# A graph-attention layer on one core: the record buffer stored as 128 full strips, edge lists loaded in three pieces, the output copied in pieces of 1248 rows

## The chip, the cores and the metric

The kernel runs on one core of a Trainium2 chip. The engines of the core are TensorE (PE in the profile, with its weight loads as PEld), VectorE (DVE), ScalarE (ACT), GpSimd (POOL) and SyncE (SP). DMAs are issued here by SP, POOL and ACT, and the packets they are made of are moved by the core's 16 DMA engines. The metric is device time of one execution in microseconds (us), as the median of several runs.

## The reference, cut to what matters

The layer has 6250 nodes of 256 features and 100,000 edges, sorted by their destination. A layer norm is followed by a graph attention (GAT) over the edges and by a linear-attention mix, and then by a mixture of experts (8 experts, the best 2 of each token). What the change touches is the attention over the edges:

```python
h = h @ W_lin + b_lin
feat = (h @ W_gat).reshape(N, NUM_HEADS, OUT_DIM)
el = jnp.sum(feat * attn_l, axis=-1)
er = jnp.sum(feat * attn_r, axis=-1)
e = jax.nn.leaky_relu(el[src] + er[dst], 0.2)
m = jax.ops.segment_max(e, dst, num_segments=N)
e = jnp.exp(e - m[dst])
s = jax.ops.segment_sum(e, dst, num_segments=N)
a = e / s[dst]
msg = feat[src] * a[:, :, None]
out = jax.ops.segment_sum(msg, dst, num_segments=N)
```

and the last step, the whole result of 6250 x 256 float32 numbers.

## The kernel before, in words

The program is a row of stages, each a block in which every engine has its own list of instructions, and each block ends when all engines have ended theirs: `prepare`, `project`, `collect`, `scan`, `message`, `update`, `route`, `experts`.

The edge list is held as **strips**: edge number `p * 782 + c` lies in partition `p`, column `c`. 128 strips of 782 are 100,096 places (`ES`), so 127 strips are full and the last one holds 686 edges (`EL_LAST`). An edge list in HBM has only 100,000 entries. So each list is loaded by two DMAs, one of 127 partitions and one of a single partition (L509 and L510, L522 and L523, L863 to L869).

`collect` gathers `el[src]` for the edges. For 28 of 46 groups of columns POOL does it by 476 indirect DMAs (L531), after its own load of `src` (L522, L523); for the other 18 groups TensorE and DVE do it by one-hot products. TensorE and DVE also compute the linear attention in this stage and count the edges of each node; they first wait for `dst` (L556, L710), which SP loads.

`scan` finds each edge's segment maximum by scans along the strips. Its DVE list is one chain (`link`: each instruction waits for the one before). Its head sets where each node's first edge lies (`sidx`, L929) and the group table (L947); then DVE waits for the loads of `dst` and of `dst` shifted by one place (`ld`, L950). Beside it POOL scatters `er` of each node to the place of its first edge in HBM, with 49 indirect DMAs (L897). When they have landed (semaphore `sc`), SP loads the scattered rows into `er_of_edge` (L876), and DVE waits for that load at L1012 before it fills the values along the strips (L1014). At the end DVE finishes the scores in two halves of the columns, ACT takes the exponential of each half into `records` (L904), and SP stores the half to HBM as soon as it is there (L882 for the first 127 strips, L883 for the last one). A record is 10 numbers (8 weights, the destination, the source), 40 bytes; one half of one strip is 391 records, 3910 numbers in a row both in SBUF and in HBM. SP then waits until all stores have landed (L884), and that ends the stage.

`message` reads the records back in groups of 256 edges from HBM (L1083), gathers the feature rows of their sources with POOL (L1097) and sums them per node with TensorE. `experts` ends with a copy of the summed rows to the output, 5 DMAs of 1250 rows issued by POOL (L1575), and a wait for them.

The order in each list is as written in the code. DMAs that one engine issues are issued in that order.

Of the kernel before, what the change touches and what calls it, by code (L numbers as in the profile page):

```python
# [35 lines left out]
P = 128  # L36
N, D = 6250, 256
E = 100000
# [7 lines left out]
STRIP = -(-E // P)  # L46
ES = STRIP * P
EL_LAST = E - (P - 1) * STRIP
# [5 lines left out]
GE = GJ * P  # L54
NG = E // GE + NT
NG += -NG % 8
TABLE = NG + -NG % P
EROWS = E + GE + P * 2
GF = D + H
CH = 512  # L60
BLK = P
# [4 lines left out]
CT = 12  # L66
X_LOADS = (NT - 1) // CT + 1
assert (NT - 1) % CT == 0
OUT_ROWS = N // 5
BIG = 1.0e30  # L70
EPS = 1.0e-5
PAD_DST = 8191
# [44 lines left out]
def settle(eng, sem):  # L117


    eng.sem_inc(sem, 1)  # L120


def prime(k, queue, sems, n=1):
# [20 lines left out]
class Kernel:  # L144
    def __init__(self, nc, ins, out):
# [8 lines left out]
        self.fill_d = d("fill_rows", (ES + NP, H))  # L154
        self.edge_d = d("edge_rows", (EROWS, H + 2))
        self.table_d = d("group_table", (2, TABLE), I32)
# [10 lines left out]
    def sb(self, stack, name, shape, dt=F32):  # L167
        return stack.enter_context(self.nc.sbuf_tensor(self.unique(name), shape, dt))
# [252 lines left out]
def collect(k):  # L421
# [73 lines left out]
    with nc.Block() as block:  # L495
        @block.sync
        def _(sp):
            w3 = lambda a: a.rearrange("(k p) n -> p k n", p=P)
            sp.dma_start(wk[:, :, :], w3(ins["L0_mix_W_qk"][1])).then_inc(ld, 16)
            sp.dma_start(wq[:, :, :], w3(ins["L0_mix_W_qk"][0])).then_inc(ld, 16)  # L500
            sp.dma_start(wv[:, :, :], w3(ins["L0_mix_W_v"])).then_inc(ld, 16)
            with nc.allow_non_contiguous_dma("short bias columns"):
                for j, a in enumerate((ins["L0_mix_b_qk"][0], ins["L0_mix_b_qk"][1], ins["L0_mix_gamma"],
                                       ins["L0_mix_beta"])):
                    sp.dma_start(cols[:, j, :], a.rearrange("(k p) -> p k", p=P)).then_inc(ld, 16)
            sp.dma_start(bv[:, :], ins["L0_mix_b_v"].partition_broadcast(P)).then_inc(ld, 16)
            sp.dma_start(blin[:, :], ins["L0_gnn_b_lin"].partition_broadcast(P)).then_inc(ld, 16)
            sp.wait_ge(pad, 2)
            sp.dma_start(dst_i[0:P - 1, :], ins["dst"][0:(P - 1) * STRIP].rearrange("(p c) -> p c", c=STRIP)).then_inc(ld, 16)  # L509
            sp.dma_start(dst_i[P - 1:P, 0:EL_LAST], ins["dst"][(P - 1) * STRIP:E].rearrange("(p c) -> p c", p=1)).then_inc(ld, 16)  # L510

        @block.gpsimd
        def _(pool):
            link = Chain(pool, own_p)
            link(pool.memset(src[:, :], 0))
            pool.sem_inc(pad, 1)

            pool.memset(m49[:, :], -BIG).then_inc(m_s, 1)
            pool.wait_ge(m_s, 1)
            pool.affine_select(out=m49[:, :], in_=m49[:, :], compare_op=ALU.not_equal, fill=0.0,  # L520
                               base=0, pattern=[[-1, NT]], channel_multiplier=1).then_inc(m_s, 1)
            pool.dma_start(src[0:P - 1, :], ins["src"][0:(P - 1) * STRIP].rearrange("(p c) -> p c", c=STRIP)).then_inc(idx_done, 16)  # L522
            pool.dma_start(src[P - 1:P, 0:EL_LAST], ins["src"][(P - 1) * STRIP:E].rearrange("(p c) -> p c", p=1)).then_inc(idx_done, 16)  # L523
            pool.wait_ge(idx_done, 32)

            def gathers(s, b):
                pool.tensor_copy(idx[:, b, :], src[:, ds(s * COLS, COLS)]).then_inc(own_p, 1)
                pool.wait_ge(own_p, s + 2)
                settle(pool, k.passed)
                for c in range(COLS):  # L530
                    pool.indirect_dma_start(got[:, b, c, :], None, k.el_d[:, :],  # L531
                                            IndexOn(ap=idx[:, b, c:c + 1], axis=0)).then_inc(g_land[b], 16)

            def keep(s, b, n):
                pool.wait_ge(g_land[b], 16 * COLS * n)
                pool.tensor_copy(k.el_e[:, ds(s * COLS, COLS), :], got[:, b, :, :]).then_inc(kept, 1)
                pool.wait_ge(kept, s + 1)

            for b in range(2):
                gathers(b, b)  # L540
            with pool.Fori(1, GATHERED // 2) as i:
                for b in range(2):
                    keep(2 * i + b - 2, b, i)
                    gathers(2 * i + b, b)
            for b in range(2):
                keep(GATHERED - 2 + b, b, GATHERED // 2)

        @block.vector
        def _(dve):
# [3 lines left out]
            link(dve.memset(zf[:, :], 0.0))  # L553
            link(dve.memset(zb[:, :], 0.0))
            dve.sem_inc(z, 1)
            dve.wait_ge(ld, 16 * 11)  # L556

            link(dve.tensor_copy(iotab[:, :], k.iota[:, :]))
            link(dve.tensor_single_scalar(lo_i[:, :], dst_i[:, :], P - 1, ALU.bitwise_and))
# [65 lines left out]
                link(dve.tensor_tensor(k.w_lin[:, m, :], pk[m][:, 0:D], k.w_lin[:, m, :], ALU.add))  # L625
            link(dve.tensor_tensor(k.cb[:, :], px[:, 0:D], blin[:, :], ALU.add))

            dve.wait_ge(idx_done, 32)
            dve.wait_ge(m_s, 2)
            src_o = src[:, GATHERED * COLS:STRIP]  # L630
            link(dve.tensor_single_scalar(slo_i[:, :], src_o, P - 1, ALU.bitwise_and))
# [75 lines left out]

        @block.tensor
        def _(pe):
            pe.wait_ge(ld, 16 * 11)  # L710
            pe.wait_ge(z, 1)
            for c, w in chunks(pe):
                pe.wait_ge(kt_mx, c + 1)
# [107 lines left out]
def scan(k):  # L821
# [3 lines left out]
    nc, ins = k.nc, k.ins  # L825
    st = ExitStack()
    sb = lambda *a: k.sb(st, *a)
    R = H + 2
    prev, src = sb("dst_before", [P, STRIP], I32), sb("src_strips", [P, STRIP], I32)
    neg, negr, pcont, zero = (sb(n, [P, STRIP]) for n in ("run_starts", "run_ends_reversed", "run_from_before", "zero_strip"))  # L830
    run, fl = sb("running_max", [P, STRIP, H]), sb("er_of_edge", [P, STRIP, H])
    rec = sb("records", [P, STRIP, R])
    rev = rec[:, :, 0:H]
    tail = sb("tail_records", [P, (EROWS - E) // P, R])
    flip = sb("flip", [P, P])

    carry = [[sb(f"{n}{j}", s) for n, s in (("strip", [P, 2 * H]), ("stripT", [H, P]), ("lastT", [H, P]),
# [18 lines left out]
    body = (P - 1) * STRIP  # L856
    halves = ((0, STRIP // 2), (STRIP // 2, STRIP))
    with nc.Block() as block:
        @block.sync
        def _(sp):  # L860
            dst = ins["dst"]
            sp.wait_ge(pad, 1)
            sp.dma_start(k.dst_i[0:P - 1, :], dst[0:body].rearrange("(p c) -> p c", c=STRIP)).then_inc(ld, 16)  # L863
            sp.dma_start(k.dst_i[P - 1:P, 0:EL_LAST], dst[body:E].rearrange("(p c) -> p c", p=1)).then_inc(ld, 16)
            sp.dma_start(prev[0:1, 1:STRIP], dst[0:STRIP - 1].rearrange("(p c) -> p c", p=1)).then_inc(ld, 16)
            sp.dma_start(prev[1:P - 1, :], dst[STRIP - 1:body - 1].rearrange("(p c) -> p c", c=STRIP)).then_inc(ld, 16)
            sp.dma_start(prev[P - 1:P, 0:EL_LAST + 1], dst[body - 1:E].rearrange("(p c) -> p c", p=1)).then_inc(ld, 16)
            sp.dma_start(src[0:P - 1, :], ins["src"][0:body].rearrange("(p c) -> p c", c=STRIP)).then_inc(ld_e, 16)
            sp.dma_start(src[P - 1:P, 0:EL_LAST], ins["src"][body:E].rearrange("(p c) -> p c", p=1)).then_inc(ld_e, 16)  # L869
            sp.wait_ge(t_s, 2)  # L870
            with nc.allow_non_contiguous_dma("a small table, once"):
                for j in range(2):
                    sp.dma_start(k.table_d[j, :].rearrange("(c p) -> p c", p=P), table[:, j, :]).then_inc(stored, 16)
            sp.wait_ge(sc, 16 * NT)
            sp.wait_ge(half, 1)
            sp.dma_start(fl[:, :, :].rearrange("p c h -> p (c h)"), k.fill_d[0:ES, :].rearrange("(p c) h -> p (c h)", p=P)).then_inc(fill_in, 16)  # L876
            sp.wait_ge(half, 3)
            sp.dma_start(k.edge_d[E:EROWS, :].rearrange("(p c) r -> p (c r)", p=P), tail[:, :, :].rearrange("p c r -> p (c r)")).then_inc(stored, 16)
            for n, (a, z) in enumerate(halves):
                sp.wait_ge(ex, n + 1)  # L880
                z2 = min(z, EL_LAST)
                sp.dma_start(k.edge_d[0:body, :].rearrange("(p c) r -> p c r", c=STRIP)[:, a:z, :], rec[0:P - 1, a:z, :]).then_inc(stored, 16)  # L882
                sp.dma_start(k.edge_d[body:E, :].rearrange("(p c) r -> p c r", p=1)[:, a:z2, :], rec[P - 1:P, a:z2, :]).then_inc(stored, 16)  # L883
            sp.wait_ge(stored, 16 * 7)  # L884

        @block.gpsimd
        def _(pool):
# [19 lines left out]
        def _(dve):  # L907
# [39 lines left out]
            link(dve.tensor_scalar(table[:, 1, :], tg[:, :, 0], float(NT - 1), None, ALU.min))  # L947
            dve.sem_inc(t_s, 1)

            dve.wait_ge(ld, 80)  # L950
            link(dve.memset(zero[:, :], 0.0))
            link(dve.tensor_tensor(k.cont[:, :], k.dst_i[:, :], prev[:, :], ALU.is_equal))
            link(dve.tensor_scalar(neg[:, :], k.cont[:, :], 1.0, BIG, ALU.subtract, ALU.mult))
# [48 lines left out]
                link(dve.tensor_tensor_scan(rev[:, :, h], negr[:, :], rev[:, :, h], carry[1][4][:, h:h + 1], ALU.add, ALU.max))  # L1002
            link(dve.tensor_tensor(run[:, :, :], run[:, :, :], rev[:, ::-1, :], ALU.max))

            dve.wait_ge(ld_e, 32)
            link(dve.memset(tail[:, :, :], 0.0))
            link(dve.memset(tail[:, :, H:H + 1], float(PAD_DST)))
            link(dve.tensor_copy(rec[:, :, H], k.dst_i[:, :]))
# [440 lines left out]
def experts(k):  # L1449


    nc, ins = k.nc, k.ins
    st = ExitStack()
    sb = lambda *a: k.sb(st, *a)
# [14 lines left out]
    x_in, x2_in, x_got, stored, added = ([k.sem(f"p8_{n}{b}") for b in range(2)] for n in (  # L1469
        "tokens", "x2", "tokens_gathered", "stored", "added"))  # L1470
    filled, tok_in, tok_s, tok_pe, x_own, own = (k.sem("p8_" + n) for n in (
        "slots_filled", "slot_rows", "slot_columns", "slots_turned", "index", "dve"))
# [29 lines left out]
    with nc.Block() as block:  # L1502
# [20 lines left out]
        def _(pool):  # L1523
# [48 lines left out]
                pool.wait_ge(added[b], 16 * (NB // 2 - NT // 2 + b))  # L1572

            for a in range(0, N, OUT_ROWS):
                pool.dma_start(k.out[a:a + OUT_ROWS, :], k.acc_d[a:a + OUT_ROWS, :]).then_inc(tok_in, 16)  # L1575
            pool.wait_ge(tok_in, 16 * (1 + N // OUT_ROWS))

        @block.vector
        def _(dve):
# [225 lines left out]
```

## Time and profile before

| what | us |
|---|---|
| median of 3 runs | 3957.94 |
| lowest and highest of them | 3942.18 and 3971.58 |
| the profiled execution: its span, from first to last instruction | 3973.7 |
| of it `prepare` and `project` | 0 to 146.5 |
| `collect` | 146.5 to 872.5 |
| `scan` | 872.5 to 1186.7 |
| `message` | 1186.7 to 2387.9 |
| `update`, `route` and `experts` | 2387.9 to 3973.7 |

The profiled execution's own time is its span; it was a little longer than the longest of the three timed runs. In the profile, SPq is SP's queue of DMA issues; a number behind it is how long the issue held the queue. A wait is named by the engine and line that waited and by what ended the wait. "issue" is time in which the engine waited for nothing that the profile shows.

Over `collect` POOL was busy for 549 us of 726, TensorE for 594 and DVE for 459. Over `scan`, 314.2 us long, DVE was busy for 156.0 us, POOL for 69.1, ACT for 7.0 and TensorE for 5.5.

### The profile page before, as it was taken

How to read it: one execution, taken by the hardware profiler on the slowest of the kernel's cores; microseconds unless marked ns; L12 is line 12 of the kernel's file. 1: busy time of each engine (PE TensorE's matmuls, PEld its weight loads, DVE VectorE, ACT ScalarE, POOL GpSimd, SP SyncE). 2: the span in 40 equal slices, each digit the busy share in tenths (PEclk: the TensorE clock that was granted, in tenths of full speed). 3: DMA queues.
4: the chain of work that ended last, by engine and by line, in shares of the span. 5: the costliest groups of instructions: out<-in, count | busy, mean ns of one | idle time of the engine just before them, and what ended most of it. 6: DMA issues, size and time to landing. Idle time of an engine off the chain costs nothing. (4 is left out here: it accounts for less than half of the span.)

```text
span 3973.7 us, 59507 instructions
## 1 busy us (share of the span) xinstructions
PE 2850.0 (72%) x11724; PEld 1811.5 (46%) x11725; DVE 1894.9 (48%) x3949; ACT 707.5 (18%) x2323; POOL 2007.2 (51%) x2164
## 2 busy tenths in 40 slices
PE   4478799930005666666666659817999999999996
PEld 3257444410003434343434336604666676666664
DVE  4369666639506555555555544522333333333331
ACT  2223122200000000000000002302332222222221
POOL 1478777765006777777777752354000333333332
PEclk8899799965556676667676655958999999999998
DMA  4200000001003333333333372364111121212123
GB/s 146 51 3 2 3 3 3 3 11 38 16 25 86 104 104 104 102 104 105 104 104 105 104 82 75 120 147 99 51 48 48 35 34 32 34 32 33 33 33 83
DMA packets 238560, 243.16 MB, mean 61 GB/s; under 512 B 126807, under 2 KB 203175, under 8 KB 237606
## 3 DMA queue, kind: packets, MB, share of 16 engines
q0 software_dynamic: 82800, 152.14, 16.8%
q1 hardware_dynamic: 135766, 72.86, 6.7%
q10 hardware_dynamic: 19968, 17.86, 2.1%
q8 instruction: 10, 0.16, 0.0%
q14 instruction: 16, 0.13, 0.0%
HBM read 195.23 MB, written 53.86 MB: 63 GB/s over the span
## 5 line engine op out<-in xcount | busy, mean ns | idle before, releaser
L1162 PE MATMUL pSum<-group_weighted,group_onehot 128*128 128x264 f32 x1760 | 754.2, 583 | 631.7 <-DVE group_weighted L1133 418.1
L1097 POOL DMA_INDIRECT group_feat<-feat_rows,group_records x880 | 883.5, 1004 | 309.7 <-issue 255.2
L1162 PEld LDWEIGHTS pSum<-group_weighted,group_onehot 128*128 128x128 f32 x1760 | 451.4, 278 | 934.2 <-issue 854.8
L1692 PE MATMUL pY<-w_down,hiddenT 128*128 x2464 | 559.1, 380 | 71.8 <-ACT hiddenT L1648 71.4
L531 POOL DMA_INDIRECT gathered_el<-el_rows,gather_index x476 | 520.0, 1092 | 159.3 <-issue 136.5
L1676 PE MATMUL pH<-w_up,tokensT 128*128 x1232 | 581.9, 595 | 0.5 <-issue 0.5
L1692 PEld LDWEIGHTS pY<-w_down,hiddenT 128*128 128x128 f32 x2464 | 467.8, 190 | 203.4 <-issue 147.3
L1648 ACT ACTIVATE hiddenT<-pG,b_up 128x128 f32<-128x128 f32 x1232 | 334.3, 383 | 771.3 <-PE pG L1684 771.1
L1550 POOL DMA_INDIRECT sum_rows<-result,sum_index x105 | 167.9, 1599 | 440.6 <-DVE result L1604 419.5
L1589 DVE COPY hidden<-pH 128x512 f32<-128x512 f32 x308 | 212.8, 691 | 361.5 <-PE pH L1676 361.5
L1133 DVE TENSOR_TENSOR group_weighted<-group_feat,group_records 128x512 f32<-128x512 f32 x440 | 303.0, 689 | 156.5 <-DMA group_feat<-feat_rows,group_records 154.8
L1108 ACT ACTIVATE group_weighted<-group_records 128x16 f32<-128x16 f32 x440 | 94.9, 216 | 1230.3 <-DMA group_records<-edge_rows 619.8
L1594 DVE TENSOR_TENSOR result_plus_bias<-pY,b_down_rows 128x256 f32<-128x256 f32 x154 | 65.3, 424 | 517.2 <-PE pY L1692 517.2
L1130 DVE TENSOR_SCALAR group_onehot<-node_numbers,group_records 128x128 f32 x880 | 223.5, 306 | 160.3 <-issue 157.4
L1143 DVE TENSOR_TENSOR node_sums<-node_sums,pSum 128x264 f32 x440 | 186.3, 423 | 198.6 <-PE pSum L1162 198.4
L1676 PEld LDWEIGHTS pH<-w_up,tokensT 128*128 128x128 f32 x1232 | 211.0, 191 | 150.1 <-issue 150.0
L1536 POOL COPY token_index<-tokens_of_block 128x1 int32 (+1 forms) x105 | 76.8, 731 | 349.4 <-PE pX L1668 349.4
L1684 PEld LDWEIGHTS pG<-ident,hidden 128*128 128x128 f32 x1232 | 144.3, 141 | 80.8 <-issue 80.7
L1684 PE MATMUL pG<-ident,hidden 128*128 128x128 f32 x1232 | 159.7, 273 | 0.0
L1539 POOL DMA_INDIRECT tokens<-x2n_rows,token_index x105 | 105.4, 1004 | 87.0 <-POOL token_index L1536 85.0
L666 DVE TENSOR_REDUCE exp_stage<-pP 128x8 f32<-128x392 f32 x162 | 91.7, 566 | 73.1 <-PE pP L813 72.9
L590 DVE TENSOR_TENSOR onehot_lo<-iota_bf,dst_lo 128x2176 bf16<-128x2176 bf16 x49 | 118.0, 2407 | 0.3 <-issue 0.3
(345 smaller groups left out, 3049.5 us busy)
## 6 DMA issues: line engine op xcount, KB each, us to landing
group_feat<-feat_rows,group_records POOLq DMA_INDIRECT x880, 2.8
w_up<-in_L_ffn_W1p ACTq DMA_DIRECT2D x8, 1024.0 KB, 11.5
w_down<-in_L_ffn_W2p ACTq DMA_DIRECT2D x8, 1024.0 KB, 14.4
gathered_el<-el_rows,gather_index POOLq DMA_INDIRECT x476, 2.3
group_records<-edge_rows SPq DMA_DIRECT2D x440, 10.0 KB, 1.8
tokens<-x2n_rows SPq DMA_DIRECT2D x49, 128.0 KB, 2.1
out<-sum_rows POOLq DMA_DIRECT2D x5, 1250.0 KB, 13.4
xn<-in_x SPq DMA_DIRECT2D x4, 1536.0 KB
```

Source lines behind the costliest of these rows:

```text
L531: pool.indirect_dma_start(got[:, b, c, :], None, k.el_d[:, :], IndexOn(ap=idx[:, b, c:c + 1], axis=0)).then_inc(g_land[b], 16)
L1097: pool.indirect_dma_start(feat[:, u, j, :], None, k.feat_d[:, :], IndexOn(ap=rec[:, u, at:at + 1].bitcast(I32), axis=0)).then_inc(feat_in[ ...
L1130: dve.tensor_scalar(oh[:, u, j, :], nodes[:, ds(tile[u] * P, P)], rec[:, u, j * R + H:j * R + H + 1], None, ALU.is_equal)
L1133: last = dve.tensor_tensor(wt[:, u, :, 0:D].rearrange("p j (h c) -> p j h c", h=H), feat[:, u, :, :].rearrange("p j (h c) -> p j h c", h=H ...
L1143: dve.tensor_tensor(k.agg[:, ds(tile[u], 1), :], k.agg[:, ds(tile[u], 1), :], ps[u][:, 0:GF].unsqueeze(1), ALU.add).then_inc(sum_done, 1)
L1162: last = nc.tensor.matmul(ps[u][:, 0:GF], oh[:, u, j, :], wt[:, u, j, :], start=j == 0, stop=j == GJ - 1)
L1550: pool.indirect_dma_start(k.acc_d[:, :], IndexOn(ap=sidx[:, b, :], axis=0), y[:, b, :], None, compute_op=ALU.add).then_inc(added[b], 16)
L1589: dve.tensor_copy(hp[:, b, j * HF:(j + 1) * HF], ph[j][:, :]).then_inc(hp_s, 1)
L1648: nc.scalar.activation(ht[:, b, c * P:(c + 1) * P], pg[c // 4][:, c % 4 * P:(c % 4 + 1) * P], ACT.Gelu, bias=b1[:, ds(e, 1), c]).then_inc( ...
L1676: last = nc.tensor.matmul(ph[j][:, :], xt[:, b, c * P:(c + 1) * P], w1[:, ds(e, 1), c, j * HF:(j + 1) * HF], start=c == 0, stop=c == DK - 1)
L1684: last = nc.tensor.transpose(pg[c // 4][:, c % 4 * P:(c % 4 + 1) * P], hp[:, b, c * P:(c + 1) * P], k.ident[:, :])
L1692: last = nc.tensor.matmul(py[b][:, 0:D], ht[:, b, c * P:(c + 1) * P], w2[:, ds(e, 1), c, :], start=c == 0, stop=c == FK - 1)
```

## The change

Edge lists are loaded by a new helper, by three DMAs instead of two: 112 strips, 15 strips, and the last strip with its 686 entries. `dst` shifted by one place is cut in the same way, as 1 + 112 + 14 + 1 strips. It concerns the loads of `dst` and `src` by SP in `scan`, of `dst` by SP in `collect`, and of `src` by POOL in `collect`. The waits count the added DMAs.

The table of records in HBM gets `ES` rows in front, with the places behind edge 100,000 in it, and 256 rows behind them. Each half of the records is stored by one DMA of all 128 strips; the padding behind it (`tail`) shrinks from 40 to 20 numbers per partition. The output is copied in five pieces of 1248 rows and one of 10.

```diff
-EROWS = E + GE + P * 2
+EROWS = ES + GE
...
-OUT_ROWS = N // 5
+OUT_ROWS = 1248
+BULK = P - P % 16 - 16
...
+def load_strips(queue, out, of, sem):
+    for a, z in ((0, BULK), (BULK, P - 1)):
+        queue.dma_start(out[a:z, :], of[a * STRIP:z * STRIP].rearrange("(p c) -> p c", c=STRIP)).then_inc(sem, 16)
+    queue.dma_start(out[P - 1:P, 0:EL_LAST], of[(P - 1) * STRIP:E].rearrange("(p c) -> p c", p=1)).then_inc(sem, 16)
...
@@ collect, SP @@
-            sp.dma_start(dst_i[0:P - 1, :], ins["dst"][0:(P - 1) * STRIP].rearrange("(p c) -> p c", c=STRIP)).then_inc(ld, 16)
-            sp.dma_start(dst_i[P - 1:P, 0:EL_LAST], ins["dst"][(P - 1) * STRIP:E].rearrange("(p c) -> p c", p=1)).then_inc(ld, 16)
+            load_strips(sp, dst_i, ins["dst"], ld)
@@ collect, POOL @@
-            pool.dma_start(src[0:P - 1, :], ins["src"][0:(P - 1) * STRIP].rearrange("(p c) -> p c", c=STRIP)).then_inc(idx_done, 16)
-            pool.dma_start(src[P - 1:P, 0:EL_LAST], ins["src"][(P - 1) * STRIP:E].rearrange("(p c) -> p c", p=1)).then_inc(idx_done, 16)
-            pool.wait_ge(idx_done, 32)
+            load_strips(pool, src, ins["src"], idx_done)
+            pool.wait_ge(idx_done, 48)
...
@@ scan, SP @@
-            sp.dma_start(k.dst_i[0:P - 1, :], dst[0:body].rearrange("(p c) -> p c", c=STRIP)).then_inc(ld, 16)
-            sp.dma_start(k.dst_i[P - 1:P, 0:EL_LAST], dst[body:E].rearrange("(p c) -> p c", p=1)).then_inc(ld, 16)
+            load_strips(sp, k.dst_i, dst, ld)
             sp.dma_start(prev[0:1, 1:STRIP], dst[0:STRIP - 1].rearrange("(p c) -> p c", p=1)).then_inc(ld, 16)
-            sp.dma_start(prev[1:P - 1, :], dst[STRIP - 1:body - 1].rearrange("(p c) -> p c", c=STRIP)).then_inc(ld, 16)
+            for a, z in ((1, BULK + 1), (BULK + 1, P - 1)):
+                sp.dma_start(prev[a:z, :], dst[a * STRIP - 1:z * STRIP - 1].rearrange("(p c) -> p c", c=STRIP)).then_inc(ld, 16)
             sp.dma_start(prev[P - 1:P, 0:EL_LAST + 1], dst[body - 1:E].rearrange("(p c) -> p c", p=1)).then_inc(ld, 16)
-            sp.dma_start(src[0:P - 1, :], ins["src"][0:body].rearrange("(p c) -> p c", c=STRIP)).then_inc(ld_e, 16)
-            sp.dma_start(src[P - 1:P, 0:EL_LAST], ins["src"][body:E].rearrange("(p c) -> p c", p=1)).then_inc(ld_e, 16)
+            load_strips(sp, src, ins["src"], ld_e)
...
             for n, (a, z) in enumerate(halves):
                 sp.wait_ge(ex, n + 1)
-                z2 = min(z, EL_LAST)
-                sp.dma_start(k.edge_d[0:body, :].rearrange("(p c) r -> p c r", c=STRIP)[:, a:z, :], rec[0:P - 1, a:z, :]).then_inc(stored, 16)
-                sp.dma_start(k.edge_d[body:E, :].rearrange("(p c) r -> p c r", p=1)[:, a:z2, :], rec[P - 1:P, a:z2, :]).then_inc(stored, 16)
-            sp.wait_ge(stored, 16 * 7)
+                sp.dma_start(k.edge_d[0:ES, :].rearrange("(p c) r -> p c r", c=STRIP)[:, a:z, :], rec[:, a:z, :]).then_inc(stored, 16)
+            sp.wait_ge(stored, 16 * 5)
...
@@ experts, POOL @@
             for a in range(0, N, OUT_ROWS):
-                pool.dma_start(k.out[a:a + OUT_ROWS, :], k.acc_d[a:a + OUT_ROWS, :]).then_inc(tok_in, 16)
+                z = min(a + OUT_ROWS, N)
+                pool.dma_start(k.out[a:z, :], k.acc_d[a:z, :]).then_inc(tok_in, 16)
```

No other instruction of any engine is added, removed or moved.

## Rows read from the trace of the kernel before

**Rows 1.** Timeline of SP's queue; columns: start, length in us, engine, line, operation.

```profile
1034.85 0.26 SPq L882 DMA_DIRECT2D edge_rows<-records  x1
1035.16 34.15 SPq L883 DMA_DIRECT2D edge_rows<-records  x1
...
1071.14 71.19 SPq L883 DMA_DIRECT2D edge_rows<-records  x1
1186.74 0.22 SPq L1075 DMA_DIRECT2D table_row<-group_table  x1
```

**Rows 2.** Waits of SP's queue: who waited for what, total us, times, longest.

```profile
SPq L858 <- DMA edge_rows<-records: 44.0, 1, 44.0
```

**Rows 3.** Windows: from:to, length, busy PE, PEld, DVE, ACT, POOL, PEclk, DMA, GB/s.

```profile
964.00:972.00 8.00, 0.00 (x0) 0.00 (x0) 7.86 (x5) 0.00 (x0) 0.00 (x0) 0.50 1.01 400
...
1070.00:1143.00 73.00, 0.00 (x0) 0.00 (x0) 0.00 (x0) 0.00 (x0) 0.00 (x0) 0.50 0.06 27
...
3946.00:3964.00 18.00, 0.00 (x0) 0.00 (x0) 0.00 (x0) 0.00 (x0) 0.65 (x2) 0.50 0.99 320
```

**Rows 4.** Timeline of ACT: the exponential of the second half of the records.

```profile
1049.70 2.84 ACT L904 ACTIVATE records<-el_of_edge 128x3128 f32<-128x3128 f32 x1 [14.87 <-DVEq L1027]
```

**Rows 5.** DMA issues: operation, count, KB of each, median us from issue to landing.

```profile
out<-sum_rows POOLq DMA_DIRECT2D x5, 1250.0 KB, 13.4
...
er_of_edge<-fill_rows SPq DMA_DIRECT2D x1, 3128.0 KB, 10.0
fill_rows<-zeros SPq DMA_DIRECT2D x3, 1024.0 KB, 9.2
...
src_strips<-in_src POOLq DMA_DIRECT2D x1, 387.9 KB, 5.2
...
src_strips<-in_src POOLq DMA_DIRECT2D x1, 2.7 KB, 5.3
```

**Rows 6.** Waits of DVE and POOL at the start of `collect` and of `scan`.

```profile
DVE iota_bf L558 <- DMA dst_int<-in_dst: 22.4, 1, 22.4
...
DVE dst_strips L909 <- PEq L495: 40.3, 1, 40.3
...
POOL node_int L888 <- POOLq L495: 6.1, 1, 6.1
```

**Rows 7.** Timeline of POOL at the start of `collect`.

```profile
148.75 0.53 POOL L523 DMA_DIRECT2D src_strips<-in_src  x1
```

**Rows 8.** Timeline of DVE in `scan`; in brackets, idle time before and what ended it.

```profile
894.87 0.71 DVE L951 MEMSET zero_strip<- 128x782 f32 x1 [11.69 <-DMA dst_before<-in_dst]
...
898.41 6.68 DVE L958 TENSOR_TENSOR records<-el_of_edge 128x6256 f32<-128x6256 f32 x1
...
906.95 14.55 DVE L961 TENSOR_TENSOR_SCAN running_max<-run_starts,el_of_edge 128x782 f32<-128x782 f32 x8
...
974.43 6.67 DVE L1003 TENSOR_TENSOR running_max<-running_max,records 128x6256 f32<-128x6256 f32 x1
...
983.34 14.55 DVE L1014 TENSOR_TENSOR_SCAN er_of_edge<-run_continues,er_of_edge 128x782 f32<-128x782 f32 x8 [0.15 <-DVE records L1009]
```

**Rows 9.** Timeline of POOL in `scan`: four of the 49 scatters, the first and the last among them.

```profile
878.99 1.05 POOL L897 DMA_INDIRECT fill_rows<-el_er,first_edge  x1 [5.63 <-DVEq L930]
...
899.66 6.27 POOL L897 DMA_INDIRECT fill_rows<-el_er,first_edge  x1 [0.30 <-issue]
...
908.00 1.51 POOL L897 DMA_INDIRECT fill_rows<-el_er,first_edge  x1 [0.30 <-issue]
...
960.18 1.80 POOL L897 DMA_INDIRECT fill_rows<-el_er,first_edge  x1 [0.30 <-issue]
```

**Rows 10.** Timeline of SP's queue in `scan`: first load of `dst`; load of the scattered rows.

```profile
875.41 0.23 SPq L863 DMA_DIRECT2D dst_strips<-in_dst  x1
...
963.13 0.34 SPq L876 DMA_DIRECT2D er_of_edge<-fill_rows  x1
```

**Rows 11.** DMA queues of the page: packets, MB, share of 16 engines' span.

```profile
q1 hardware_dynamic: 135766, 72.86, 6.7%
```

More of the change, by code:

```diff
@@ L555, in _ @@
             dve.sem_inc(z, 1)
-            dve.wait_ge(ld, 16 * 11)
+            dve.wait_ge(ld, 16 * 12)
             link(dve.tensor_copy(iotab[:, :], k.iota[:, :]))
@@ L626, in _ @@
             link(dve.tensor_tensor(k.cb[:, :], px[:, 0:D], blin[:, :], ALU.add))
-            dve.wait_ge(idx_done, 32)
+            dve.wait_ge(idx_done, 48)
             dve.wait_ge(m_s, 2)
@@ L709, in _ @@
         def _(pe):
-            pe.wait_ge(ld, 16 * 11)
+            pe.wait_ge(ld, 16 * 12)
             pe.wait_ge(z, 1)
@@ L833, in scan @@
     rev = rec[:, :, 0:H]
-    tail = sb("tail_records", [P, (EROWS - E) // P, R])
+    tail = sb("tail_records", [P, (EROWS - ES) // P, R])
     flip = sb("flip", [P, P])
@@ L877, in _ @@
             sp.wait_ge(half, 3)
-            sp.dma_start(k.edge_d[E:EROWS, :].rearrange("(p c) r -> p (c r)", p=P), tail[:, :, :].rearrange("p c r -> p (c r)")).then_inc(stored, 16)
+            sp.dma_start(k.edge_d[ES:EROWS, :].rearrange("(p c) r -> p (c r)", p=P), tail[:, :, :].rearrange("p c r -> p (c r)")).then_inc(stored, 16)
             for n, (a, z) in enumerate(halves):
                 sp.wait_ge(ex, n + 1)
-                z2 = min(z, EL_LAST)
-                sp.dma_start(k.edge_d[0:body, :].rearrange("(p c) r -> p c r", c=STRIP)[:, a:z, :], rec[0:P - 1, a:z, :]).then_inc(stored, 16)
-                sp.dma_start(k.edge_d[body:E, :].rearrange("(p c) r -> p c r", p=1)[:, a:z2, :], rec[P - 1:P, a:z2, :]).then_inc(stored, 16)
-            sp.wait_ge(stored, 16 * 7)
+                sp.dma_start(k.edge_d[0:ES, :].rearrange("(p c) r -> p c r", c=STRIP)[:, a:z, :], rec[:, a:z, :]).then_inc(stored, 16)
+            sp.wait_ge(stored, 16 * 5)
         @block.gpsimd
@@ L948, in _ @@
             dve.sem_inc(t_s, 1)
-            dve.wait_ge(ld, 80)
+            dve.wait_ge(ld, 112)
             link(dve.memset(zero[:, :], 0.0))
@@ L1003, in _ @@
             link(dve.tensor_tensor(run[:, :, :], run[:, :, :], rev[:, ::-1, :], ALU.max))
-            dve.wait_ge(ld_e, 32)
+            dve.wait_ge(ld_e, 48)
             link(dve.memset(tail[:, :, :], 0.0))
@@ L1574, in _ @@
             for a in range(0, N, OUT_ROWS):
-                pool.dma_start(k.out[a:a + OUT_ROWS, :], k.acc_d[a:a + OUT_ROWS, :]).then_inc(tok_in, 16)
-            pool.wait_ge(tok_in, 16 * (1 + N // OUT_ROWS))
+                z = min(a + OUT_ROWS, N)
+                pool.dma_start(k.out[a:z, :], k.acc_d[a:z, :]).then_inc(tok_in, 16)
+            pool.wait_ge(tok_in, 16 * (1 - -N // OUT_ROWS))
         @block.vector
```

## The prediction, made before the changed kernel ran

> **What bounds the kernel now.** I read SP's waits first, then its queue over the end of `scan`, then the windows over the same stretch. SP ends `scan` with a wait of 44.0 us for the stored records [rows 2]. Before it, the queue was held for 34.15 and 71.19 us by the two issues of the single last strip [rows 1]: they stand behind the 127-strip stores and could not go on. The first store is issued at 1034.85, the last issue ends at 1071.14 + 71.19 = 1142.33, and the wait at 1142.33 + 44.0 = 1186.33; `message` starts at 1186.74 [rows 1]. So the stores take 151.5 us, and from 1070 to 1143 no engine computes at all. The window tells how: 27 GB/s, 0.06 of 16 DMA engines [rows 3], which is one engine of 16. A load of all 128 partitions keeps all of them busy, 400 GB/s in the first row [rows 3]. The 127-strip stores thus run on one engine; their bytes (two halves of 127 x 3910 x 4 B, with the last strip 4.0 MB) at 27 GB/s give 148 us, which is the stretch. This stretch is on the path of everything, since every engine waits for the block's end.
>
> **The store (L882, L883).** Removed: two issues of a single strip. Changed: two stores of 128 strips, 2.0 MB each. The first half still starts at 1034.85; the second when ACT has the second half, 1049.70 + 2.84 = 1052.54 [rows 4], so at about 1052.6. How long 2.0 MB of 128 partitions take is not in the trace as a store. The nearest row is the load of `er_of_edge`: 3128 KB, 3.2 MB, landed after 10.0 us [rows 5], 8.0 of it at 400 GB/s [rows 3], so 2.0 us are fixed. Two MB at 400 GB/s are 5.0 us, with the fixed part 7.0. From below, 16 engines at the 27 GB/s that one of them gave make 432 GB/s, 4.6 + 2.0 = 6.6 us. From above, the zero stores of 1024 KB, which queued behind each other, landed after 9.2 us [rows 5]; twice that is 18.4 us. I take 7.0, since that row has the same 128 partitions and long rows and nothing queued in front. The first half is through by 1034.85 + 7.0 = 1041.9, so the second finds the engines free and lands at 1059.6. Against 1186.33 that is **126.7 us less** (bounds 115.3 and 127.1). The padding store shrinks by 10 KB and is long done by then: nothing.
>
> **Loads in `collect`.** DVE and TensorE wait for `dst`, DVE 22.4 us [rows 6]; 388 KB at 27 GB/s are 14.4 us, and on 16 engines about as much of the wait should go. But POOL ends this stage: at its end DVE had been idle for 40.3 us, POOL for 6.1, all of it the block's end [rows 6]. The 34 us between them cover the whole gain, and without POOL's gathers they would be the price of the old load. DVE's work still lies wholly inside POOL's, so POOL is hindered by as much DVE work as before; I cost that at 0, within 2 us either way. POOL's own `src` load gets a third issue ahead of the gathers, 0.53 us by the row of the second [rows 7]: **0.6 us more**, on the path. It has no transfer of its own to wait for: the loads of 387.9 and 2.7 KB landed 5.2 and 5.3 us after their issues, side by side [rows 5].
>
> The Trainium skill, "DMA: Bandwidth & Descriptors", section "Rules for kernel authors", speaks against cutting a transfer by partitions (the parts serialize, use one of 128 partitions), and its section on the anatomy of a DMA puts the fixed cost near 2.0 us; by that the third load would cost an estimated 2.0 us here, and the sum below would be 1.4 us longer.
>
> **Loads in `scan`.** DVE waits 11.69 us for `dst` shifted, until 894.87 [rows 8]; it arrives at 883.18. With all loads spread, SP's seven issues start at 875.41 as before [rows 10]; at 0.5 us each and 3 us to the landing of the last they are in by 882, so the wait goes and DVE's chain starts 11.5 us earlier. What is late next is the load of the scattered rows, for which DVE waits at L1012. Before, SP issued it at 963.13 [rows 10] and it landed 10.0 us later, at 973.1, while DVE came to it only at 983.3 [rows 8]: 10.2 us of slack. If POOL's scatters kept their pace, DVE would come at 971.8 and wait until 973.1, a gain of 10.2 us. But they will not. The scatters go at 1.29 us each while DVE is idle or has short work (the 17th starts at 899.66, the first at 878.99 [rows 9]), and the one at 899.66 took 6.27 us, until 905.93, under DVE's 6.68 us TENSOR_TENSOR that ended at 905.09 [rows 8, 9]. Under the eight scans of 14.55 / 8 = 1.82 us the scatter at 908.00 took 1.51, with the 0.30 before it 1.81 us [rows 8, 9]. So one scatter passes per long DVE instruction. In the 11.5 us that DVE no longer idles POOL did 11.5 / 1.29 = 9 scatters; those 9 now fall behind, relative to DVE. Before, the 49th started at 960.18 [rows 9], beside the first of the last eight scans. Counted on in DVE's old time, one per scan, seven pass beside the remaining scans, the eighth meets the TENSOR_TENSOR that starts at 974.43 and lasts 6.67 us [rows 8] and is held until about 982, the ninth ends near 983.5. Shifted by 11.5 that is 972.0, against 960.18 + 1.80 = 961.98 before. SP issues its load 1.15 us after the last scatter, at 973.2, it lands at 983.2, and L1014 starts there: 983.34 before. **Gain 0** (bounds 10.2 less and 1 more).
>
> The Trainium skill, "SBUF — State Buffer", section "Who interferes with whom", says that a DVE instruction with two SBUF inputs blocks a GpSimd instruction that reads SBUF, and infers in the same place that a tensor_tensor leaves descriptor generation alone; the 6.27 us row agrees with the first and not with the second. By the second the scatters would keep their pace and the gain would be the 10.2 us, the first rival below.
>
> **Output.** The five pieces already run on all 16 engines, 0.99 busy, 320 GB/s [rows 3], and land 13.4 us after issue in the median since they queue [rows 5]. The bytes stay. The sixth issue, about 0.5 us by [rows 7], is made while the others still move. Cost 0; at most the 2.0 us fixed part of a DMA that lands alone, and no gain beyond 1 us, as the engines were full.
>
> **Sum.** 3973.7 - 126.7 + 0.6 = 3847.6 us for the profiled execution. That one lay 15.8 us above the median of the timed runs, so their median should come to **3832 us**.
>
> **Rivals.**
> 1. *The scatters are not held, and the scan loads pay too.* For it: scatters beside short DVE instructions run at full pace. Against: the rows of 6.27 and 1.51 us. Time 3832 - 10 = 3822.
> 2. *The store direction is slower than the load.* 18.4 instead of 7.0 us, by the zero stores. Against: those queued behind other stores. Time 3843.
> 3. *It does not spread:* 128 strips stay on one engine. For it: no row shows a store of this shape. Against: 128-partition loads do spread. Nothing goes but the single-strip issues; 3958 + 0.6, about 3959.
> 4. *Slower: the store is cut into records.* The HBM side steps over 782 records of 40 B; if the new 128-strip form went as one packet per record, 100,096 packets would be needed. The mean packet of SP's queue cost 0.067 x 16 x 3973.7 / 135766 = 31.4 ns [rows 11]; on 16 engines 196 us, 45 us more than the 151.5: 4003. It decides from 24 ns per packet on (151.5 x 16 / 100,096). Against: the 127-strip store has the same view of the records and moved them at 1.5 ns each on one engine, so its packets hold many records; and the whole queue has only 135,766 packets in the run.
>
> **Chances and range.** Forecast 0.72, first rival 0.16, second 0.06, third 0.03, fourth 0.03. Single runs before lay from 15.8 below to 13.6 above their median, and most of the range is that. Down, it takes in the first rival's 10.2 us and part of that spread: 3809. Up, the slower store, the output's 2 us and the spread: 3850. A change under 1%, 40 us, cannot be told from none; only rivals 3 (no change) and 4 (slower) are not faster than that: 0.94 faster, 0.03 the same, 0.03 slower.
>
> **What would show it.** In the new profile: no issue of records holding SP's queue; the window of the stores near 400 GB/s with a DMA share near 1 instead of 0.06; SP's last wait of `scan` down from 44.0 us to about 7; `message` starting near 1060. DVE's 11.69 us at L951 gone, and in its place a wait of about 10 us at L1014, with the last scatter ending near 972. DVE's wait for `dst` in `collect` down by 14 us and its idle time at the end of `collect` up by as much. It is wrong if `scan` still ends later than 1075, if L1014 starts near 973, or if `message`, which is not touched, changes its length.

## The result, and the profile after

The changed kernel took 3822.06 us in the median of 5 runs, the kernel before 3957.94 in the runs beside it: a ratio of 0.9665, 95% interval 0.9635 to 0.9696. The forecast was 3832 us, 0.9682 of the time before. Two later sets of runs gave 3830.55 (ratio 0.9665 [0.9629, 0.9701]) and 3853.57 (0.9728 [0.9684, 0.9772]); the forecast's ratio lies inside the first two intervals and just below the third, and 3853.57 us is 3.6 us above the upper end of the forecast's range (3809 to 3850). The execution that was profiled with the first result was not a usual one (3990.9 us, TensorE's clock at 0.50 from 440 to 1280 us; the last section returns to it), so "after" below is the profile of the first of the two later sets, whose span is 3834.7 us.

SP's queue over `scan` (start, length, line, operation), to be read beside [rows 1, 10]:

```profile
877.64 0.79 SPq L128 DMA_DIRECT2D dst_strips<-in_dst  x2
...
975.87 0.33 SPq L882 DMA_DIRECT2D er_of_edge<-fill_rows  x1
...
1037.53 18.05 SPq L887 DMA_DIRECT2D edge_rows<-records  x2
1061.71 0.24 SPq L1079 DMA_DIRECT2D table_row<-group_table  x1
```

The second row is two stores together, from the start of the first to the end of the second; each issue took 0.33 us. Before, the two issues of the single strip held the queue for 34.15 and 71.19 us [rows 1]. The last wait of SP in this stage (total, times, longest) stands against the 44.0 us of [rows 2]:

```profile
SPq L865 <- DMA edge_rows<-records: 5.7, 1, 5.7
```

Windows over the two stores (from:to, length, busy PE, PEld, DVE, ACT, POOL, granted clock, DMA share, GB/s), against 0.06 and 27 GB/s in [rows 3]:

```profile
1038.00:1043.00 5.00, 0.00 (x0) 0.00 (x0) 4.93 (x3) 0.00 (x0) 0.00 (x0) 0.50 0.95 400
...
1056.00:1061.00 5.00, 0.00 (x0) 0.00 (x0) 0.00 (x0) 0.00 (x0) 0.00 (x0) 0.50 0.95 400
```

So the stores now run on all 16 engines. How long after its issue each of them landed (operation, count, KB of each, median us):

```profile
edge_rows<-records SPq DMA_DIRECT2D x2, 1955.0 KB, 6.1
```

From the first store's issue to the start of `message` it was 1186.74 - 1034.85 = 151.9 us before and is 1061.71 - 1037.53 = 24.2 now: 127.7 less.

DVE's waits, and the timelines of DVE and POOL in `scan`, to be read beside [rows 6, 8, 9]:

```profile
DVE er_of_edge L1018 <- DMA er_of_edge<-fill_rows: 12.0, 1, 12.0
...
DVE iota_bf L565 <- DMA dst_int<-in_dst: 8.1, 1, 8.1
```

```profile
885.76 0.71 DVE L955 MEMSET zero_strip<- 128x782 f32 x1 [0.34 <-DVE table L951]
...
889.25 6.68 DVE L962 TENSOR_TENSOR records<-el_of_edge 128x6256 f32<-128x6256 f32 x1
...
965.27 6.68 DVE L1007 TENSOR_TENSOR running_max<-running_max,records 128x6256 f32<-128x6256 f32 x1
```

```profile
890.50 6.27 POOL L901 DMA_INDIRECT fill_rows<-el_er,first_edge  x1 [0.31 <-issue]
...
966.32 6.92 POOL L901 DMA_INDIRECT fill_rows<-el_er,first_edge  x1 [0.31 <-issue]
973.54 1.19 POOL L901 DMA_INDIRECT fill_rows<-el_er,first_edge  x1 [0.30 <-issue]
```

The wait of 11.69 us ahead of the memset of `zero_strip` is gone (0.34, on DVE itself), and DVE's chain starts 885.76 - 877.64 = 8.1 us after the first load's issue instead of 894.87 - 875.41 = 19.5. In its place stands a wait of 12.0 us for the scattered rows. The scatter at 890.50 and the last but one, at 966.32, are each held under a 6.68 us TENSOR_TENSOR: 6.27 and 6.92 us, where the last one took 1.19.

The stages, from each stage's first DMA issue to the next's:

| us | before | after |
|---|---|---|
| up to `collect` | 146.5 | 149.7 |
| `collect` | 728.9 | 727.9 |
| `scan` | 311.3 | 184.1 |
| `message` | 1201.2 | 1199.6 |
| `update`, `route` | 227.3 | 203.9 |
| `experts` up to the copy to the output | 1328.8 | 1339.8 |
| the copy to the end | 29.7 | 29.7 |

`scan` lost 127.2 us. The 23 us in `update` and `route`, and the 11 the other way in `experts`, are not the change: with their code untouched, the two stages lasted from 197.0 us (stores of 112 + 16 strips, below) to 240.3 us (memsets on POOL, below) in the profiles of the experiments, and `experts` up to the copy lasted 1327.0 us in the profile of the same changed kernel that was taken with the first result.

### The profile page after: what moved, and what is told of

It reads as the page before. It is cut to its first block and busy times, and to the rows that moved or that the text cites. A ratio compares the mean times of both kernels' runs of the same rounds, so it can differ in the third digit from the quotient of the medians.

```text
span 3990.9 us, 59511 instructions
## 1 busy us (share of the span) xinstructions
PE 3059.4 (77%) x11724; PEld 1827.9 (46%) x11725; DVE 1898.3 (48%) x3949; ACT 710.8 (18%) x2323; POOL 1997.5 (50%) x2166
## 5 line engine op out<-in xcount | busy, mean ns | idle before, releaser
L538 POOL DMA_INDIRECT gathered_el<-el_rows,gather_index x476 | 506.4, 1064 | 159.3 <-issue 136.5
L1697 PEld LDWEIGHTS pY<-w_down,hiddenT 128*128 128x128 f32 x2464 | 468.6, 191 | 197.0 <-issue 141.4
L818 PE MATMUL pP<-el_parts,lo_turned 128*128 128x392 bf16 x486 | 188.4, 526 | 0.0
```

The costliest lines, as they stand in the source:

```text
L818: nc.tensor.matmul(out, loT[:, x, c - a, :], tab[:, j, :, :].rearrange("p h t -> p (h t)"), start=j == 0, stop=False)
L1697: last = nc.tensor.matmul(py[b][:, 0:D], ht[:, b, c * P:(c + 1) * P], w2[:, ds(e, 1), c, :], start=c == 0, stop=c == FK - 1)
```

## The experiments

**The changed kernel again, and the two halves of the change alone.** Unaltered:

> The changed kernel once more, unaltered, so that the others have it beside them on the same chip. Theory: about 3822 us by its median on record, with scan 127 us shorter than before and the output copy no different. If the forecast of 126 us less is all there is, the profile shows every stage but scan within 2 us of the kernel before; if the 10 us by which 3822 lies below the forecast of 3832 have a place of their own, a second stage is shorter by about that.

Measured: 3830.55 us and the rows above. `collect` and `message` are within 2 us of before, the output copy too; the second stretch that is shorter, `update` and `route`, is one that varies from execution to execution.

The store alone (the table of `ES` rows, the 128-strip stores, the small `tail`; all loads and the output as before):

```diff
-EROWS = E + GE + P * 2
+EROWS = ES + GE
...
-                z2 = min(z, EL_LAST)
-                sp.dma_start(k.edge_d[0:body, :]...[:, a:z, :], rec[0:P - 1, a:z, :]).then_inc(stored, 16)
-                sp.dma_start(k.edge_d[body:E, :]...[:, a:z2, :], rec[P - 1:P, a:z2, :]).then_inc(stored, 16)
+                sp.dma_start(k.edge_d[0:ES, :]...[:, a:z, :], rec[:, a:z, :]).then_inc(stored, 16)
```

> The kernel before with the 128-strip store and its table alone; edge lists and output copy as before. Theory (the store is the whole gain, the loads are covered): 126.7 us less than before, within 2 us of the changed kernel, and DVE still waits 11.7 us for the shifted destinations and then no more than 0.3 us for the scattered rows. Rival (the loads pay as well, 10 us or more): it stays 10 us or more above the changed kernel.

Measured: 3826.82 us, ratio 0.9644 [0.9614, 0.9674]; `scan` 184.0 us. DVE's waits:

```profile
DVE zero_strip L949 <- DMA dst_before<-in_dst: 12.0, 1, 12.0
DVE er_of_edge L1012 <- DVE records L1007: 0.2, 1, 0.2
```

The loads and the output alone (`load_strips`, the cut of `prev`, pieces of 1248 rows; the stores as before):

```diff
+            load_strips(sp, k.dst_i, dst, ld)
...
+            for a, z in ((1, BULK + 1), (BULK + 1, P - 1)):
+                sp.dma_start(prev[a:z, :], ...).then_inc(ld, 16)
...
+            load_strips(sp, src, ins["src"], ld_e)
```

> The kernel before with the 112 + 15 + 1 loads alone; store and output copy as before. Theory: no more than 2 us either way against before. DVE's wait of 11.7 us in scan goes and a wait of about 12 us for the scattered rows takes its place; in collect DVE's wait for the destinations falls from 22.4 us to about 8, and POOL still ends the stage. Rival (the loads pay): 10 to 15 us less than before.

Measured: 3952.98 us over 10 runs, ratio 0.9984 [0.9954, 1.0014]; `scan` 311.8 us.

```profile
DVE er_of_edge L1020 <- DMA er_of_edge<-fill_rows: 12.0, 1, 12.0
```

```profile
1034.97 34.81 SPq L889 DMA_DIRECT2D edge_rows<-records  x1
...
1071.06 72.24 SPq L889 DMA_DIRECT2D edge_rows<-records  x1
```

All of the gain is the store's. With the old loads DVE waits 12.0 us early and nothing later, with the new ones nothing early and 12.0 later: the wait moves, the stage does not change.

**How the number of strips sets the engines.** The changed kernel with each store cut as 124 + 4 strips:

```diff
-                sp.dma_start(k.edge_d[0:ES, :]...[:, a:z, :], rec[:, a:z, :]).then_inc(stored, 16)
+                for u, v in ((0, 124), (124, P)):
+                    sp.dma_start(k.edge_d[u * STRIP:v * STRIP, :]...[:, a:z, :], rec[u:v, a:z, :]).then_inc(stored, 16)
```

> The changed kernel with each half of the records stored by two DMAs, of 124 and of 4 strips. Theory (the number of DMA engines is the largest number up to 16 that divides the count of strips, so 124 strips run on 4): 31 packets of 589 ns on each of 4 engines are 18.3 us against 4.7 on 16, so the last store lands about 13 to 14 us later and the whole is as much slower than the changed kernel. Rival (any count a little under 128 but for an odd or a prime one spreads over nearly all engines): within 2 us of the changed kernel. Second rival (only exactly 128 strips spread): 124 strips on one engine take 73 us each half, the two halves end about 130 us later.

Measured: 3846.37 us, ratio 0.9703 [0.9673, 0.9733]; `scan` 206.0 us, 21.9 longer than with 128.

```profile
1034.00:1050.00 16.00, 0.00 (x0) 0.00 (x0) 12.77 (x4) 2.85 (x1) 0.00 (x0) 0.50 0.25 77
1052.00:1076.00 24.00, 0.00 (x0) 0.00 (x0) 0.00 (x0) 0.00 (x0) 0.00 (x0) 0.50 0.25 102
```

A share of 0.25 is 4 of 16 engines, as the theory had it, and both rivals fall. The size of the delay missed, 21.9 us instead of 13 to 14: the first half ran at 77 GB/s only, so it was still moving when the second was issued at 1050. Why these four engines were slower in the first half than in the second is open. Whether the second DMA of each half is to blame, and not the four engines, is tried by the same kernel cut as 112 + 16 (the edit reads `(0, 112), (112, P)`):

> The changed kernel, with each half of the records stored as 112 + 16 strips by two DMAs instead of one DMA of 128. Same bytes, same layout. Theory (16 engines share a store whose number of partitions is a multiple of 16, and a second store costs only its issue): share near 1 and 380 to 400 GB/s as with 128, the second half lands 6 to 8 us after its issue, scan 0 to 1.5 us longer than with one DMA (184 to 186 us), whole time 3822 to 3835. Rival (two stores in a row to the same table, not the four engines, made the store of 124 + 4 strips run at 77 GB/s): window well under 300 GB/s, scan 10 us longer or more.

Measured: 3840.88 us, ratio 0.9722 [0.9667, 0.9777], too wide to tell 2 us; `scan` 186.4 us, 2.3 longer than with 128. The window over the first half:

```profile
1035.00:1040.00 5.00, 0.00 (x0) 0.00 (x0) 4.97 (x2) 0.00 (x0) 0.00 (x0) 0.50 1.03 328
```

All engines are busy, at 328 GB/s and not the 380 to 400 expected; the stores landed 6.5 to 7.8 us after their issues. The rival (well under 300, 10 us longer) falls: a second DMA costs 2.3 us here, not 21.9.

**Whose queue it is.** The kernel before with its four stores issued by POOL, 127 strips and one strip as they were:

```diff
@@ scan, SP @@
-            for n, (a, z) in enumerate(halves):
-                ...
-            sp.wait_ge(stored, 16 * 7)
+            sp.wait_ge(stored, 16 * 3)
@@ scan, POOL, behind the scatters @@
+            for n, (a, z) in enumerate(halves):
+                pool.wait_ge(ex, n + 1)
+                z2 = min(z, EL_LAST)
+                pool.dma_start(k.edge_d[0:body, :]...[:, a:z, :], rec[0:P - 1, a:z, :]).then_inc(st_p, 16)
+                pool.dma_start(k.edge_d[body:E, :]...[:, a:z2, :], rec[P - 1:P, a:z2, :]).then_inc(st_p, 16)
+            pool.wait_ge(st_p, 16 * 4)
```

> The kernel before, with its four stores of records (two halves, each 127 strips and the single last strip) issued by POOL, which is idle at that point, instead of by SP. Nothing else is changed: the layout of the table, the strips and all loads are as before. Theory (which queue a store is in decides how 127 partitions are dealt out; POOL's own load of 127 strips landed after 5.2 us in the kernel before, SP's after some 16): POOL's queue deals the 127 strips over the 16 engines, window near 400 GB/s, each half lands 6 to 7 us after its issue, scan gets shorter by 120 to 127 us, whole time about 3830. Rival (127 partitions stay on one engine whoever issues them, and the small load of 388 KB only hid it): window at 27 GB/s, scan as long as before, 3955 to 3960.

Measured: 3836.44 us, ratio 0.9694 [0.9644, 0.9744]; `scan` 1072.07 - 878.54 = 193.5 us, 117.8 shorter than before. POOL's timeline at the stores, and a window over the second half:

```profile
1038.82 0.58 POOL L897 DMA_DIRECT2D edge_rows<-records  x1 [73.46 <-ACT records L905]
1039.40 0.56 POOL L898 DMA_DIRECT2D edge_rows<-records  x1
1056.22 0.54 POOL L897 DMA_DIRECT2D edge_rows<-records  x1 [16.26 <-ACT records L905]
```

```profile
1058.00:1066.00 8.00, 0.00 (x0) 0.00 (x0) 0.00 (x0) 0.00 (x0) 0.00 (x0) 0.50 0.94 218
```

The very same 127-strip store that SP's queue put on one engine keeps 0.94 of 16 engines busy from POOL's. The rival falls. The rate does not reach 400 GB/s, and the stores landed 10.4 us after their issue instead of 6 to 7; the block ended at 1072, some 5 us after the landing of the last at 1056.74 + 10.5 = 1067.2, and what those 5 us are the profile does not show (the DMA share is 0.01 in them). The Trainium skill, "DMA: Bandwidth & Descriptors", section "Why a DMA increments its semaphore by 16 and not by 1", states a rule that fits these runs: the number of engines is the largest up to 16 that divides the slowest dimension of both sides (1 for 127), with an exception for some direct copies of GpSimd's queue, which use 16 all the same. The shares of 0.06 for 127, 0.25 for 124, 0.95 for 128 and 0.94 for 127 from POOL agree with it.

**What holds the scatters.** First only the first 40 of 49 scatters, so that the edges of the last 9 groups of nodes get no `er`:

```diff
-            for t in range(NT):
+            for t in range(NT - 9):
```

> The changed kernel with 40 of its 49 scatters: the values of the last 1130 nodes are left out, so DVE's scans run over other numbers, of the same shape and count. Theory (after the loads the scattered rows are what is late, and only because DVE holds up the scatters): the 40th scatter ends at the place where the 49th of the kernel before stood against DVE's chain, so the wait of 12.0 us for the scattered rows falls to under 1 us and scan ends 11 to 12 us earlier than in the changed kernel (184.1 us from its first load to the first load of message, so 172 to 173). Rival (DVE is bound there by its own chain, or the load of the rows itself is slow): scan stays within 3 us of 184.

Measured in a single run: 3818.52 us; `scan` 172.2 us, 11.9 shorter.

```profile
DVE er_of_edge L1018 <- DVE records L1013: 0.2, 1, 0.2
```

With the last 9 scatters gone, DVE finds the rows there: the wait of 12.0 us came from the scatters, not from DVE's chain or the load of the rows. Then all 49, with DVE's first long TENSOR_TENSOR cut in six by columns:

```diff
-            link(dve.tensor_tensor(rev, k.el_e[:, ::-1, :], k.el_e[:, ::-1, :], ALU.max))
+            for a, z in ((j * STRIP // 6, (j + 1) * STRIP // 6) for j in range(6)):
+                turned_el = k.el_e[:, STRIP - z:STRIP - a, :][:, ::-1, :]
+                link(dve.tensor_tensor(rec[:, a:z, 0:H], turned_el, turned_el, ALU.max))
```

> The changed kernel, all 49 scatters, with DVE's first long TENSOR_TENSOR (6.68 us) cut into six of about 1.15 us, the same work. Theory (one scatter passes per long DVE instruction, whatever its length): five more scatters pass there, the last one is issued before the second long TENSOR_TENSOR and no longer held for 6.9 us, the wait of 12.0 us falls below 1 us, and scan is 11 to 12 us shorter than 184.1, 0.3 us of it given back for five more instructions; 3810 us or so. Rival (DVE takes the scatters' access for a share of the time, however it is cut): the scatters end where they did, scan stays at 184.

Measured: 3820.48 us, ratio 0.9651 [0.9577, 0.9724]; `scan` 172.8 us, 11.3 shorter. DVE and POOL over the copy:

```profile
886.77 7.65 DVE L964 TENSOR_TENSOR records<-el_of_edge 128x1040 f32<-128x1040 f32 x6
```

```profile
888.02 0.97 POOL L901 DMA_INDIRECT fill_rows<-el_er,first_edge  x1 [0.30 <-issue]
889.29 0.96 POOL L901 DMA_INDIRECT fill_rows<-el_er,first_edge  x1 [0.30 <-issue]
...
957.28 1.57 POOL L901 DMA_INDIRECT fill_rows<-el_er,first_edge  x1 [0.31 <-issue]
```

The same work takes 1.0 us longer on DVE, but scatters of 0.97 us pass all through it, the last one is issued at 957.28, and none meets the second TENSOR_TENSOR, which starts at 963.77. In whole times 3820.48 and 3830.55 us cannot be told apart (the ratios' intervals overlap). Then, on top, the memsets of the three strips on POOL, so that SP's loads and DVE's head need not wait for DVE's own:

```diff
+            pool.memset(k.dst_i[:, :], PAD_DST).then_inc(pad, 1)
+            pool.memset(prev[:, :], -1).then_inc(pad, 1)
+            pool.memset(src[:, :], 0).then_inc(pad, 1)
...
-            link(dve.memset(k.dst_i[:, :], PAD_DST))
-            link(dve.memset(prev[:, :], -1))
-            link(dve.memset(src[:, :], 0))
```

> The kernel with the cut TENSOR_TENSOR, and the three fills of the strips at the start of scan made by POOL, which waits there, instead of DVE. Theory: the first scatter and DVE's chain both start 2.8 us earlier, so scan is 14 to 15 us shorter than in the changed kernel, 169 to 170 us, and the whole is about 3807. Rival (POOL's fills or the loads behind them become late): 172 or more.

Measured: 3828.9 us, ratio 0.9643 [0.9587, 0.9698]. From POOL's first instruction of the stage to the start of `message` it was 1047.99 - 872.27 = 175.7 us without and 1042.86 - 868.89 = 174.0 with it: 1.7 gained, not the 2.8 expected, since DVE's head now stands behind TensorE's first products of the stage (whole times cannot show so little):

```profile
870.05 0.10 DVE L918 MEMSET tile_edges<- 128x50 f32 x1 [53.68 <-PE pB L1037]
```

**Does the shorter stage show in the whole time?** The changed kernel and the cut copy beside each other:

> The changed kernel unaltered, beside the next run, for the whole time of both on one chip. Expected 3822 to 3832, ratio to the kernel before 0.965 to 0.968.

> The changed kernel with DVE's long copy of el into records (L962, 6.68 us) cut in six, again, beside the changed kernel on one chip. Theory (the scan stage is 11 to 12 us shorter, since no scatter is held and DVE does not wait for the scattered rows; nothing gives that back later): whole time 9 to 14 us below the changed kernel of the same call, about 3815. Rival (a later stage gives it back, since message is set by other things): the two within 4 us.

Measured: 3853.57 us (3834.97 to 3870.18) and 3823.47 (3811.52 to 3859.96), ratios to the kernel before 0.9728 [0.9684, 0.9772] and 0.966 [0.9617, 0.9703]. The cut copy comes out lower, by 30 us, more than expected, and the two sets overlap; in the two profiled executions it is even the longer one, 3858.2 against 3848.7, though its `scan` is again 11.3 us shorter (172.8 against 184.1): its `update` and `route`, which the cut does not touch, lasted 235.7 us against 211.9. So neither the 9 to 14 us expected nor the rival's 4 can be read from whole times; the stage shows the gain, and 11 us is less than one execution differs from the next.

## Why the prediction was right, and where its steps missed

- **The bound.** That the stores ran on one engine, and that `scan` ended with them, was right: 27 GB/s at 0.06 became 400 GB/s at 0.95, and the third rival (128 strips stay on one engine), the second (a slower store) and the fourth (cut into records) all fall by that row.
- **The store, -126.7.** The stage got 127.2 us shorter. The mechanism was right, the landing was mis-sized: 7.0 us, of which 2.0 fixed, was taken from the load of `er_of_edge` [rows 5]; the stores landed after 6.0 and 6.1, below even the lower bound of 6.6. With 5.0 us for the bytes at 400 GB/s, an estimated 1.1 are fixed in a store, not 2.0.
- **The loads in `scan`, 0.** From the first load's issue to the first store's it was 1034.85 - 875.41 = 159.4 us before and 1037.53 - 877.64 = 159.9 after. By its own steps: the chain starts 11.3 us earlier (11.5 forecast), the last scatter ends at 974.73, 97.1 us after the first load's issue (96.6 forecast), one scatter was held 6.92 us as the last-but-one, and DVE waits 12.0 us (the working gives 983.2 - 971.8 = 11.4, the last paragraph "about 10"). That all loads would be in by 882 rested on 0.5 us per issue and 3 us to the landing, for which no row of SP's queue was shown; the seven issues took 2.5 us, 877.64 to 880.13, and DVE waited for none of the loads. The rival *The scatters are not held* falls; the cut copy and the 40 scatters show what it would have given, 11.3 and 11.9 us. The scatter that meets a whole TENSOR_TENSOR took 6.27 and 6.92 us; beside the pieces of a sixth, which come every 1.27 us, the scatters took 0.97 and also came every 1.27 us, as while DVE idles. So it is the length of one instruction that costs; whether a short piece holds a scatter for a part of its time these rows cannot tell. The Trainium skill, "SBUF — State Buffer", section "Who interferes with whom", says that an instruction of DVE with two SBUF inputs contends with a GpSimd instruction that reads SBUF, and infers that a tensor_tensor leaves descriptor generation alone. The 6.27 and 6.92 us agree with the first. That they speak against the second, as the prediction has it, is not shown: a scatter's indices lie in SBUF too, and no run here separates reading them from making descriptors.
- **The loads in `collect`, +0.6.** The term was too large, by little: it is about 0. POOL issues a third DMA, which takes 0.52 us as forecast, but its first gather starts no later:

```profile
151.22 1.25 POOL L128 DMA_DIRECT2D src_strips<-in_src  x2 [0.19 <-issue]
152.44 0.52 POOL L129 DMA_DIRECT2D src_strips<-in_src  x1
157.33 0.20 POOL L534 COPY gather_index<-src_strips 128x17 int32<-128x17 int32 x1 [4.37 <-DMA src_strips<-in_src]
```

  From POOL's first instruction of the stage to that copy it is 157.33 - 149.70 = 7.6 us after the change, and 7.6 before. The wait still ends with the landing of the last load: issued at 152.44, it landed 4.8 us later, at 157.24, where the last one before took 5.3 [rows 5], and this gave the half us back. Why it landed sooner the rows do not show; in the nine profiles of the experiments with three loads the stretch lasted 7.2 to 8.1 us, 7.7 in the mean, so a term of 0.1 us is what is left. The prediction's estimate of 2.0 us for a third load, worked out from the Trainium skill, "DMA: Bandwidth & Descriptors", does not come out here.
- **DVE in `collect`.** Its wait for `dst` fell by 14.3 us, as forecast (22.4 to 8.1; the 388 KB are 0.397 MB, at 27 GB/s 14.7 us and not 14.4). That its idle time at the end would rise by as much did not hold in this profile, where it fell:

```profile
DVE dst_strips L913 <- PEq L504: 27.8, 1, 27.8
```

  Before, it was 40.3, at a granted clock of 0.88 over 450 to 550 us. The forecast left out TensorE's clock, with which this idle time goes up and down. In that stretch TensorE was busy throughout in both of the next two rows, at a granted clock of 0.60 in the profile of after and 1.00 in that of the cut copy, where the idle time was 60.2 us.

```profile
450.00:550.00 100.00, 100.00 (x342) 32.63 (x342) 45.27 (x80) 14.13 (x20) 74.62 (x83) 0.60 0.06 3
```

```profile
450.00:550.00 100.00, 100.00 (x501) 41.72 (x501) 66.06 (x118) 21.41 (x30) 75.63 (x80) 1.00 0.06 3
```

  In the runs with the loads alone and with 124 strips the clock was 0.94 and 0.95 there and the idle time 51.5, up by 11; in the third set of the changed kernel 0.58 and 27.9. In all of these POOL ends the stage, and `collect` stays as long.
- **The output, 0.** The time from the copy's issue to the end is 29.7 us in both; the sixth piece moves beside the others. A window over the copy, against 0.99 and 320 in [rows 3]:

```profile
3806.00:3824.00 18.00, 0.00 (x0) 0.00 (x0) 0.00 (x0) 0.00 (x0) 2.11 (x5) 0.50 1.02 328
```

- **From the profiled time to the median.** The 15.8 us by which the profiled execution of before lay above its median have a place: its `update` and `route` lasted 227.3 us against 198 to 204 in the profiles of the first three experiments, its `experts` some 11 less. Taking them off, as the prediction did, was right in size, but had been argued from totals alone. How near the first median came is in part luck: the three sets of the changed kernel have medians 31.5 us apart, and `scan`'s 127.2 us is the only part of the 136 us between the first medians that a stage shows as the change's.

## What to carry to other kernels

Count the partitions of each large DMA on SP's queue before its bytes: 127 of them ran at 27 GB/s, 128 at 400, and padding the last strip costs 96 places of a table, while a transfer that must stay odd can go in a piece of a multiple of 16 and a rest, or through POOL's queue (112 + 16 cost 2.3 us more than 128 in this stage, POOL's queue 9.4). A load that comes earlier moves a wait unless everything behind it on the other engines comes earlier too; lay out who does what in the time that is freed. Where POOL issues indirect DMAs beside long DVE instructions, cut those instructions to about the length of one scatter; it gave 11.3 us of the stage here. With the old loads DVE hardly waited for the scattered rows (0.2 us), so there was nothing to gain there; no run tried the cut with them.

## What the runs showed of the hardware that was not expected

Cutting a 6.68 us TENSOR_TENSOR in six, at the price of 1.0 us on DVE, let six scatters pass in its time instead of one. POOL's queue spread 127 strips over all engines, but at 218 GB/s with a share of 0.94, where SP's 128 made 400 with 0.95: a busy engine is not an engine at its peak.

TensorE's granted clock differs between executions of one kernel, and a part of their difference in time goes with it: over the 31 runs of the kernel before that stood beside the experiments, the time falls as the mean granted clock rises (correlation -0.71). Early in `update` it is at the lower of its two levels, 1.2 GHz, and how long it stays there differs. In the kernel before this was so for most of the first 85 us; in the store of 112 + 16 strips the clock was at the full 2.4 GHz 15 us into the stage. Each row is a stretch some 45 us into `update`, with 151 products in the first and 233 in the second:

```profile
2430.00:2480.00 50.00, 50.00 (x151) 34.32 (x149) 20.23 (x62) 11.49 (x43) 13.70 (x21) 0.55 0.24 76
```

```profile
2300.00:2350.00 50.00, 47.66 (x233) 33.83 (x232) 31.87 (x99) 19.04 (x65) 21.46 (x33) 1.00 0.40 128
```

In the execution profiled with the first result, the clock in `collect` was at 0.50 from 440 us on, where TensorE was busy for 0.55 of 5 us, and stayed there although TensorE was busy without a gap from 447 us; TensorE then ended the stage instead of POOL, and `collect` lasted 908 us:

```profile
550.00:700.00 150.00, 150.00 (x455) 45.82 (x454) 61.02 (x107) 19.91 (x28) 110.77 (x128) 0.50 0.06 3
```

Why the clock falls for 50 us in one execution, for hundreds in another and hardly in a third, these runs do not settle.
